# Graph network, last attention: the gathers of POOL in fours, each four awaited

## The diff under test

After each fourth gather of a unit, and after the last one of a unit, POOL waits until all gathers that it has issued into this slot have landed. Each gather adds 16 to the slot's semaphore, so the count awaited is 16 for each gather that the slot has had. Nothing else differs; the same 398 gathers are issued in the same order.

```diff
@@ -2264,6 +2264,9 @@
                         t = (ND + i) * UT + j
                         nc.gpsimd.indirect_dma_start(ring[s][:, j, 0:D + 2], None, att_tab[1], bass.IndirectOffsetOnAxis(ap=src_i[:, t:t + 1], axis=0)
                                                      ).then_inc(rows3[s], 16)
+                        if j % 4 == 3 or j == tiles_of(i) - 1:
+
+                            pool.wait_ge(rows3[s], 16 * (UT * (i // SLOTS) + j + 1))
```

## The program it belongs to

```python
z = h @ W_fc.T
z_src, z_dst = z[src], z[dst]
ex = e @ W_edge.T
a = z_src @ blk[0] + z_dst @ blk[K] + ex @ w_e + ...   # constants of the moments
att = jnp.where(a > 0, a, 0.01 * a)
m = segment_max(att, dst)
w = exp(att - m[dst]) / segment_sum(exp(att - m[dst]), dst)[dst]
out = segment_sum(w[:, None] * (z_src + ex @ W_e2n.T), dst)
```

## Baseline

| what | us |
|---|---|
| timed runs, median | 2739.47 |
| span of the profiled execution | 2724.4 |
| POOL, gathers of the last attention (L2265), 302 + 96 | 290.9 + 90.8 busy |
| first and last of these gathers begin | 1806.1 and 2570.1 |
| additions of a gathered sum (L2529), the first and the last of 25 begin | 1984.0 and 2689.7 |
| from 2000 to 2600: TensorE before L2735, put down to "issue" | 217.8 (202 times) |
| from 2000 to 2600: VectorE before L2477, put down to "remote" | 261.5 (32 times) |
| from 2000 to 2600: POOL before L2265, waiting for TensorE (L2797) | 176.8 + 57.9 |

### One profiled run, no edit

The page is one execution under the profiler, slowest core; times in us unless marked ns, Lnnn a source line. Parts: engine busy times, 40 slices in busy tenths (PEclk is TensorE's granted clock), DMA queues, the critical chain, the costliest instruction groups (busy, mean ns, idle before and its releaser), DMA issues. The chain is left out here.

```text
span 2724.4 us, 45155 instructions
## 1 busy us (share of the span) xinstructions
PE 1507.1 (55%) x13291; PEld 1250.8 (46%) x13291; DVE 1361.2 (50%) x3516; ACT 1033.2 (38%) x2313; POOL 1291.1 (47%) x1384
## 2 busy tenths in 40 slices
PE   3555555555555555555554875851155555555596
PEld 2444434443444444434443864750144444444585
DVE  6555555555555555555556878851123333333354
ACT  3333333333333333333333905821134444444473
POOL 2555555555555555555552902637444444444400
PEclk7777777777777777777776987965566666666787
DMA  5222222222222222222221200041111111111100
GB/s 116 53 56 58 58 58 57 56 58 58 56 58 58 57 56 59 58 57 55 59 56 52 61 21 1 19 106 34 19 32 32 33 32 32 33 32 32 32 10 14
DMA packets 126436, 128.43 MB, mean 47 GB/s; under 512 B 81780, under 2 KB 89128, under 8 KB 126045
## 3 DMA queue, kind: packets, MB, share of 16 engines
q0 software_dynamic: 37824, 64.91, 10.3%
q1 hardware_dynamic: 62934, 54.96, 7.5%
q10 hardware_dynamic: 25542, 6.81, 1.1%
HBM read 116.63 MB, written 9.93 MB: 46 GB/s over the span
## 5 line engine op out<-in xcount | busy, mean ns | idle before, releaser
L634 POOL DMA_INDIRECT shared<-kv_tab,idx x784 | 771.9, 985 | 679.5 <-DVE prod L712 425.6
L837 PE MATMUL bank<-key_hot,lo_hot 128*128 128x350 f16 x784 | 219.7, 392 | 629.9 <-issue 428.6
L2265 POOL DMA_INDIRECT count<-att_tab,count x302 | 290.9, 963 | 332.0 <-PE bank L2797 209.6
L837 PEld LDWEIGHTS bank<-key_hot,lo_hot 128*128 128x128 f16 x784 | 57.8, 101 | 734.5 <-issue 722.4
L2621 ACT ACTIVATE shared<-shared 128x128 f32<-128x128 bf16 x384 | 162.9, 483 | 322.4 <-remote 221.3
L736 DVE TENSOR_TENSOR acc<-acc,bank 65x64 f32 x98 | 21.3, 217 | 502.7 <-remote 502.0
L780 ACT ACTIVATE expo<-score 128x32 f32<-128x32 f32 x98 | 22.4, 229 | 606.9 <-DVE score L716 606.9
L698 DVE TENSOR_TENSOR count<-count,bank 128x350 f32 x392 | 205.3, 524 | 83.4 <-issue 73.6
L770 ACT ACTIVATE lo_dist<-iota_neg,tile_lo 128x128 f16<-128x128 f32 x784 | 238.5, 389 | 0.0
L2735 PE MATMUL bank<-shared,ad_row 128*128 128x25 bf16 x1152 | 66.9, 178 | 252.5 <-issue 241.6
L2477 DVE TENSOR_TENSOR count<-count,bank 128x500 f32 x96 | 63.6, 662 | 266.8 <-remote 261.5
(11 more groups left out here) (523 smaller groups left out, 3194.7 us busy)
## 6 DMA issues: line engine op xcount, KB each, us to landing
shared<-in_edge_attr SPq DMA_DIRECT2D x97, 256.0 KB
shared<-kv_tab,idx POOLq DMA_INDIRECT x784
shared<-lo_tab SPq DMA_DIRECT2D x24, 512.0 KB
count<-att_tab,count POOLq DMA_INDIRECT x302
qwin<-q_tab ACTq DMA_DIRECT2D x196, 16.0 KB
kv_tab<-count SPq DMA_DIRECT2D x1, 1600.0 KB, 10.4
idx<-in_src SPq DMA_DIRECT2D x97, 4.0 KB, 1.6
g_edge<-att_tab,count POOLq DMA_INDIRECT x96
```

What stands on the lines that cost most here:

```text
L634: nc.gpsimd.indirect_dma_start(kv[:, s, c, :], None, kv_tab, bass.IndirectOffsetOnAxis(ap=idx[:, s, c:c + 1], axis=0)).then_inc(kv_in[s], 16)
L837: last = nc.tensor.matmul(bank[6 + q % 2][:, 0:KC], lo_hot[:, c, :], key_hot[:, c, :], start=i == 0, stop=i == GT - 1)
L2265: nc.gpsimd.indirect_dma_start(ring[s][:, j, 0:D + 2], None, att_tab[1], bass.IndirectOffsetOnAxis(ap=src_i[:, t:t + 1], axis=0)).then_inc ...
```

## Measured

New time over old: 0.9202, so faster.

The kernel takes 2531.47 us (2528.16 to 2534.33, 4 runs) against 2743.81 us before: a ratio of 0.9202 with a 95% interval of 0.916 to 0.9243. The span of the profiled execution went from 2724.4 to 2526.4 us.

The account below looks back on a forecast made before the run. POOL was to pace the last attention's loop: 24 units x 25.2 us and 22 us for the last end near 2433 us; adding 10, 35 and 15 gives about 2495; with remaining holding up, 2530 us, range 2480 to 2650.

Parts of the forecast that it names:

- It is the run, not the number of gathers or their data: Last attention: the unbroken run of gathers costs, making the ring come free every 34.1 us against 18.7 us without gathers.
- VectorE stands still through the first 112 gathers: Filling the ring: VectorE waits 100.95 us for a signal that comes only after the last of these gathers.
- The other side: Rival: each gather costs others 0.96 us whatever the pauses; unit 35 us, end about 2760 us; slower by over 0.3%: 0.06.
- POOL becomes the limit: Last attention's loop: if pauses let the signals through, POOL paces it, its unit below 34.1 us and above 18.7 us.
- POOL's own price: POOL's time to issue sixteen gathers in fours, each 3 x 1.25 + 2.5 = 6.3 us: about 25 us in place of 20.
- the sum: Whole kernel: last gather's end near 2433 us, plus about 10, 35 and 15 us, gives about 2495 us.
- holding up that would remain: Loop of the last attention: some delay stays, up to 27 or 28 us a unit, moving about 2495 to 2530 us.
- The consumers need only 18.7 us: Last attention, once gathers are over: one pass between additions of gathered sums takes 18.7 us, taken as the consumers' need.

## Afterwards

### Why the prediction was right, and where a step was off

The main cause: an unbroken run of POOL's gathers, one each 1.25 us, holds up the other engines, and breaking it into fours with a pause after each takes most of that away. TensorE's idle time put down to "issue" fell from 152.5 to 26.3 us in 350 us of the loop, the standstill of 100.95 us in the fill became 0.56 us, and the kernel went from 2743.81 to 2531.47 us. Moving the same waits one four later, so that POOL does not pause, gave 2754.02 us, the old time.

- *It is the run, not the number of gathers or their data.* It held. All 398 gathers are still issued. Gathers of 8 bytes a row in place of 264, without waits, took 2751.33 us. Waiting after eights took 2729.81 us, with 149.1 us of the same idle time; waiting after pairs left 6.2 us of it, with 168 gathers in the 350 us as before. Read too broadly was only that VectorE stands still through the first 112 gathers: its wait begins at 1859.3 us, 53 us after the first of them.
- *The other side: a fixed loss of some 0.96 us for each gather, and a landing seen only after 5 us.* It fell: in the 350 us there are more gathers after than before (212 against 168), and TensorE loses a sixth as much. The landing was mostly seen 2.7 to 2.8 us after the start.
- *POOL becomes the limit.* It held. A pass takes 26.5 us, POOL's unit takes 26.5 us, and VectorE waits 10.8 us in each pass for rows. Waiting after pairs, which costs POOL 33.2 us a unit, took 2681.81 us.
- *POOL's own price, 25.2 us a unit and a last gather near 2433 us.* Mis-sized: 26.5 us and 2480.7 us. POOL mostly goes on 2.7 to 2.8 us after the start of the last gather of a four, now and then up to 4.1 us, where 2.5 was taken; that is 24 x 1.3 = 31 us over the loop. Another 15 us is the later start in this profile, for which the sum had 15 us at its end, between the span and the timed runs. The sum gave 2495 us, and the forecast of 2530 us added 35 us for holding up that would remain. POOL's own price filled that room in its place, so that 2531.47 came out so close to 2530 is luck in part.
- *The consumers need only 18.7 us, so POOL's unit lies well above them.* This step failed. That figure came from passes without gathers. With fours running and rows lying ready (no waits in the fill, fours afterwards) most passes took 25 to 26.5 us, and TensorE lost 55.2 us in the 350 us. The two limits are nearly equal; the remainder of the holding up is hidden, not gone. So waiting after sixes gained nothing (2528.17 us; 0.9266 of before, where fours had 0.9202): POOL's unit fell to 25.2 us, but the passes took 27.9 us, since the signals were late again.
- *Where the gain lies.* In the trace 108.8 us come from the fill and 107.0 us from the 24 passes. The halves do not add up as runs: without the waits in the fill the kernel took 2587.7 us, 56 us more than with them, since the ring then starts full and the 24 passes after it take 531.7 us in place of 598.7.

What in the issuing of a gather holds the others up is open. It isn't the bytes. POOL's writing of descriptors and the signals that end each gather were not told apart, and each gather had 128 rows in every run. It is also open whether the pause itself counts or the slower pace that it brings: in a run a gather starts each 1.25 us, and over a unit of POOL one each 1.43 us with eights, 1.58 with sixes, 1.66 with fours and 2.08 with pairs. No run spaced the gathers evenly at such a pace without a pause.

### What to carry to other kernels

When other engines slow down together while one engine issues many gathers, look at their timeline inside one run of gathers: late signals and single instructions with idle time put down to "issue" mean that the run itself costs. Break it into short runs with a real pause; a wait that is already met when it is reached did nothing here (2754.02 us). Then weigh two limits, the issuer's own time for a unit (here 33.2 us with pairs, 26.5 with fours) against what the run still costs the others, and measure two or three lengths, since the change from four to eight took nearly all of the gain away.

### What was not expected of the hardware

- The holding up has an onset. In runs of eight TensorE went on freely for 6.0 to 6.6 us (nine passes), in runs of sixteen for 6.3 to 7.4 us (ten passes), and then passed one instruction every 0.7 to 1.4 us, now and then 2.1. The onset is not fixed: in the fill of the kernel before, TensorE ran freely until 1827 us, 21 us after the first gather, and later passed one instruction every 2.1 to 3.5 us. In the loop a pause of 1.8 us after four gathers nearly keeps it off (26.3 us lost in 350), the same pause after eight does not (149.1 us).
- Of the 48 matmuls in a row that build the weights of the sources (L2735 before, L2738 after) only the last sends a signal, and the others are held up as well. The idle time before them comes in steps (0.5, 1.2, 1.9 and 2.6 us), with 264 bytes a row and with 8.
- The DMA engines were busy for only 15% of the 350 us before the change: the profile's shares of busy time show nothing of this limit.
